# A fused stack of deformable convolution, selective scans and two attention layers on eight cores: Softplus from ScalarE's table, gated waits, reordered matmuls and matmuls of zeros in the attention layers

## The edit

The change has these parts:

- Mamba's step sizes are taken with one Softplus activation, which needs its own table load; the operations that made them before are gone from ScalarE and GpSimd. XM, the gates' activations, the Softplus, the copies of U for the last direction and of YK now stand together behind the decays of unit 5. DA has a ring of 6 buffers and not 4.
- GpSimd waits for the first split of B and C (`bc_first`) ahead of its step inputs; its gate operations have another order, and HCS, the sum of a unit's two products, is gone: TensorE sums unit 8 as it does the others.
- VectorE takes `high_part(1)` behind the inputs of unit 0.
- TensorE has the direct gather of tap 7 ahead of the matmul that adds YG, the hats of tap 8 in two parts at earlier places, and the projection matmuls of the step weights behind the last gather; the copy of their result on ScalarE stands behind X1. In the scan stage the Mamba matmuls stand behind the sums of unit 1, `spread_dt(2)` behind the sums of unit 0, `spread_u(3)` and `spread_dt(3)` behind those of unit 2. One matmul for F stands ahead of the wait for GM.
- In each attention layer three matmuls of a column of zeros (512 columns each) stand in TensorE's waits, two ahead of the first transposes and one between the images; one of the two behind the last gather is gone.

```diff
@@ -27,7 +27,7 @@
 DXZ = 18
-DA_RING = 4
+DA_RING = 6
 M_RING = 4
@@ -376,6 +372,7 @@
             pool.wait_ge(xc_ready, 1)
+            pool.wait_ge(bc_first, 1)
             step_inputs(0)
@@ -385,36 +382,22 @@
             pool.tensor_scalar(OM[:, :], TH[:, :], -0.5, 0.5, ALU.mult, ALU.add).then_inc(om_ready, 1)
-            pool.tensor_scalar(E0[:, :], TH[:, :], 0.5, 0.5, ALU.mult, ALU.add).then_inc(e0_ready, 1)
             pool.wait_ge(om_ready, 1)
             pool.tensor_scalar(SZB[:, :], SZO[:, :], col(LNB), 1.0, ALU.mult, ALU.mult).then_inc(gates_ready, 1)
-            pool.tensor_scalar(SZG[:, :], SZO[:, :], col(LNG), 1.0, ALU.mult, ALU.mult).then_inc(gates_ready, 1)
-            pool.wait_ge(szm_ready, 1)
-            pool.wait_ge(e0_ready, 1)
-            pool.tensor_tensor(SZME[:, :], SZM[:, :], E0[:, :], ALU.mult).then_inc(gates_ready, 1)
-            pool.wait_ge(dte_ready, 1)
-            pool.tensor_scalar(DTS[:, :], DTE[:, :], 1.0, 1.0, ALU.mult, ALU.add).then_inc(dts_ready, 1)
-            pool.wait_ge(dts_ready, 1)
-            pool.tensor_scalar(DTS[:, :], DTS[:, :], 1.0, -1.0, ALU.mult, ALU.add).then_inc(dts_ready, 1)
-            pool.wait_ge(dts_ready, 2)
-            pool.tensor_tensor(DTT[:, :], DTE[:, :], DTS[:, :], ALU.subtract).then_inc(dtt_ready, 1)
-            pool.wait_ge(dtt_ready, 1)
-            pool.wait_ge(dtr_ready, 1)
-            pool.tensor_tensor(DTT[:, :], DTT[:, :], DTR[:, :], ALU.add).then_inc(dtu_ready, 1)
-            pool.wait_ge(dtu_ready, 1)
-            third(MAMBA)
-            pool.wait_ge(dtl_ready, 1)
-            pool.tensor_tensor(DT[:, 2, :], DTT[:, :], DTL[:, :], ALU.add).then_inc(mdt_ready, 1)
+            pool.tensor_scalar(E0[:, :], TH[:, :], 0.5, 0.5, ALU.mult, ALU.add).then_inc(e0_ready, 1)
             pool.wait_ge(mdt_ready, 1)
             pool.wait_ge(um_ready, 1)
-            pool.wait_ge(hc_ready, SS_UNITS + 1)
-            pool.tensor_tensor(HCS[:, :], HC[:, SS_UNITS % 2, 0, :], HC[:, SS_UNITS % 2, 1, :], ALU.add).then_inc(hcs_ready, 1)
+            third(MAMBA)
+            pool.tensor_scalar(SZG[:, :], SZO[:, :], col(LNG), 1.0, ALU.mult, ALU.mult).then_inc(gates_ready, 1)
+            pool.wait_ge(szm_ready, 1)
+            pool.wait_ge(e0_ready, 1)
+            pool.wait_ge(gates_ready, 2)
+            pool.tensor_tensor(SZME[:, :], SZM[:, :], E0[:, :], ALU.mult).then_inc(gates_ready, 1)
@@ -489,13 +472,16 @@
+                if t == TURNED:
+                    pe.wait_ge(abs_ready, CHUNKS)
                 pe.wait_ge(m_ready, t + 1)
                             mm = pe.matmul(bank(B_X1)[at:at + C, 0:L], Z[:, b, ch, t * C:(t + 1) * C],
-                                           MB[:, t % M_RING, ch, b * L:(b + 1) * L], start=False,
+                                           MB[:, t % M_RING, ch, b * L:(b + 1) * L],
+                                           start=(t == TURNED and ch == 0),
                                            stop=(t == K2 - 1 and ch == NC2 - 1), skip_group_check=True)
@@ -552,22 +538,28 @@
             pe.wait_ge(z_ready, 2)
-            pe.wait_ge(ld_wide, 16)
             for t in range(K2):
                 else:
-                    if t == TURNED:
-                        step_weights()
-                        pe.wait_ge(yg_ready, 1)
-                        pe.wait_ge(abs_ready, CHUNKS)
-                        pe.matmul(bank(B_X1)[:, 0:L], WIDE[:, W_SUMCH, :], YG[:, :], start=True, stop=False,
-                                  skip_group_check=True)
                     gather_direct(t)
-                if t + 3 < K2:
+                if t == TURNED:
+                    pe.wait_ge(ld_wide, 16)
+                    pe.wait_ge(yg_ready, 1)
+                    pe.matmul(bank(B_X1)[:, 0:L], WIDE[:, W_SUMCH, :], YG[:, :], start=False, stop=False, skip_group_check=True)
+                if t + 3 < K2 - 1:
                     hats(t + 3)
-            keep_warm(2)
+                if t + 4 == K2 - 1:
+                    pe.wait_ge(hi_ready, K2)
+                    pe.wait_ge(lo_ready, K2)
+                    x_hats(K2 - 1)
+                if t == TURNED - 1:
+                    y_hats(K2 - 1)
+            step_weights()
+            keep_warm(1)
             pe.wait_ge(cw_ready, 2)
@@ -680,47 +672,41 @@
                     spread_b(n + 2)
+                if n == SS_UNITS:
+                    pe.wait_ge(sq_ready, 1)
+                    pe.wait_ge(da_ready, SS_UNITS)
+                    pe.matmul(bank(B_VAR)[:, 0:L], SMALLW[:, S_ONES, :], SQ[0:HALF, :], start=True, stop=True)\
+                        .then_inc(var_done, 1)
                 if n + 1 < UNITS:
                     spread_c(n + 1)
-                if n == 2:
+                if n == COL_UNITS:
+                    pe.wait_ge(dcenter_ready, 1)
+                    pe.wait_ge(yk_ready, 1)
+                    pe.matmul(bank(B_YS)[:, 0:L], DCENTER[:, :], XC[0:HALF, :], start=True, stop=False)
+                    pe.matmul(bank(B_YS)[:, 0:L], WIDE[:, W_ID, :], YK[:, :], start=False, stop=False)
+                sum_states(n)
+                if n == 0:
+                    mamba_conv(3)
+                    pe.matmul(bank(B_MIX)[:, L:2 * L], WIDE[:, W_MZ, :], XDWP[:, 3:3 + L], start=True, stop=True)\
+                        .then_inc(mix_done, 1)
+                    spread_u(2)
+                    spread_dt(2)
+                if n == 1:
                     pe.wait_ge(xm_ready, 1)
                     low_rank(NG, XM).then_inc(mdt_done, 1)
-                if n == SS_UNITS:
-                    pe.wait_ge(sq_ready, 1)
-                    pe.wait_ge(da_ready, SS_UNITS)
-                    pe.matmul(bank(B_VAR)[:, 0:L], SMALLW[:, S_ONES, :], SQ[0:HALF, :], start=True, stop=True)\
-                        .then_inc(var_done, 1)
-                    pe.wait_ge(hcs_ready, 1)
-                    pe.matmul(bank(B_YM)[:, 0:L], WIDE[:, W_SUMH, :], HCS[:, :], start=False, stop=False)\
-                        .then_inc(ysum_done, 1)
-                else:
-                    if n == COL_UNITS:
-                        pe.wait_ge(dcenter_ready, 1)
-                        pe.wait_ge(yk_ready, 1)
-                        pe.matmul(bank(B_YS)[:, 0:L], DCENTER[:, :], XC[0:HALF, :], start=True, stop=False)
-                        pe.matmul(bank(B_YS)[:, 0:L], WIDE[:, W_ID, :], YK[:, :], start=False, stop=False)
-                    sum_states(n)
-                if n == 0:
-                    mamba_conv(3)
-                    pe.matmul(bank(B_MIX)[:, L:2 * L], WIDE[:, W_MZ, :], XDWP[:, 3:3 + L], start=True, stop=True)\
-                        .then_inc(mix_done, 1)
-                    spread_u(2)
-                if n == 1:
-                    spread_dt(2)
-                if n == SS_UNITS - 5:
+                if n == 2:
                     spread_u(3)
                     pe.wait_ge(ld_att, 16)
-                    pe.wait_ge(ill_ready, 1)
+                    pe.wait_ge(sz_ready, 1)
                     for i in ((FOLD_OUT, FOLD_MOUT) if n == 2 else (FOLD_V,)):
@@ -758,10 +744,10 @@
             pe.matmul(qk, FW[:, FW_OUT:FW_OUT + P], G[:, :], start=False, stop=False)
+            pe.matmul(bank(B_F)[:, 0:L], SMALLW[:, S_OUTW, :], G[0:HALF, :], start=False, stop=False)
             pe.wait_ge(gm_ready, 1)
-            pe.matmul(bank(B_F)[:, 0:L], SMALLW[:, S_OUTW, :], G[0:HALF, :], start=False, stop=False)
             pe.matmul(bank(B_F)[:, 0:L], SMALLW[:, S_MOUTW, :], GM[0:HALF, :], start=False, stop=True)\
@@ -792,7 +778,10 @@
+                keep_warm(2, B_WARM_ATT)
                 for b in range(NB):
+                    if b:
+                        keep_warm(1, B_PT[1][0])
                     for ch in range(NC2):
@@ -883,9 +872,6 @@
-            act.wait_ge(wdt_done, 1)
-            act.activation(WDT[:, :, :], bank(B_WDT)[0:HALF, 0:3 * P].rearrange("p (i m) -> p i m", i=3), ACT.Copy)\
-                .then_inc(wdt_ready, 1)
             act.wait_ge(pads_zero, 2)
@@ -894,6 +880,10 @@
                                bias=BNT[rows, :], scale=BNS[rows, :]).then_inc(x1_ready, 1)
+            act.wait_ge(wdt_done, 1)
+            act.activation(WDT[:, :, :], bank(B_WDT)[0:HALF, 0:3 * P].rearrange("p (i m) -> p i m", i=3), ACT.Copy)\
+                .then_inc(wdt_ready, 1)
@@ -929,17 +919,32 @@
             for n in range(UNITS):
-                if n == SS_UNITS - 2:
-                    act.wait_ge(ysum_done, COL_UNITS)
-                    act.activation(YK[:, :].rearrange("p (h w) -> p w h", h=HH),
-                                   bank(B_YS)[:, 0:L].rearrange("p (w h) -> p w h", h=HH), ACT.Copy).then_inc(yk_ready, 1)
-                    keep_u(3)
                 decays(n)
                     act.activation(BC[:, SETS[2], :], bc_of(2), ACT.Copy).then_inc(bc_mhi, 1)
+                if n == 3:
+                    keep_u(2)
+                if n == DA_RING - 1:
+                    act.preload_act_table_set("silu_and_others")
```

(74 more changed lines are left out.)

## The program it belongs to

```python
# L0: deformable 3x3 convolution (9 taps, bilinear sampling), batch norm, SiLU
off = conv2d(x, offset_w) + offset_b
y = einsum('ncphw,ocp->nohw', bilinear_gather(x, positions(off)), deform_w)
x = silu((y - mean) * gamma * rsqrt(var + eps) + beta)
# L1: two selective scans, mixed by a gate
def _selective_scan(xs, dts, A, Bs, Cs, D):
    # h = h * exp(dt * A) + dt * B * x ;  y = sum_s(h * C) + D * x, over 256 steps, 8 states
    ...
# _ss2d: x @ in_w -> depthwise conv -> silu -> xproj -> dts = softplus(dt_w @ dtr + dt_b)
#        -> 4 directions of _selective_scan -> sum -> layer norm * silu(z) -> out_w
# _mamba: depthwise conv of x, then x @ in_w -> causal conv of 4 -> silu -> xproj
#        -> dts = softplus(dt_w @ dtr + dt_b) -> one _selective_scan -> * silu(z) -> out_w
E0 = sigmoid(einsum('bchw,oc->bohw', x, illum_w))
x = (1 - E0) * f_illum + E0 * f_refl + x
# L2, L3: attention over the 256 pixels, one head of 32 channels
q, k, v = wq @ x + bq, wk @ x + bk, wv @ x + bv
x = gamma * (v @ softmax(q^T k).T) + x        # L2 divides the scores by 256
```

## Where the time went without the edit

| | |
|---|---|
| time, median of 3 runs | 84.57 us (84.41 to 84.66) |
| the profiled execution's own time | 84.97 us |
| its span, slowest core | 83.2 us |
| spans of cores 0 to 7 | 82.7, 83.2, 81.8, 82.4, 82.7, 83.2, 82.4, 83.2 us |
| mean granted TensorE clock of cores 0 to 7 | 0.969, 0.979, 1.000, 0.979, 0.968, 0.979, 0.979, 0.979 |
| PE busy, matmuls | 72.5 us, 87% |
| DVE busy | 59.1 us, 71% |
| ACT busy | 46.4 us, 56% |
| POOL busy | 37.6 us, 45% |

### Its profile

One profiled execution on the slowest core, in us unless ns is written; L12 is line 12 of the kernel. 1 busy time (PEld: TensorE's weight loads), 2 busy tenths in 40 slices (PEclk: granted clock), 3 DMA queues, 4 the chain that ended last, 5 costly groups with the idle time before them and its releaser, 6 DMA issues.

```text
span 83.2 us, 1306 instructions; the slowest of 8 cores (81.8 to 83.2 us)
## 1 busy us (share of the span) xinstructions
PE 72.5 (87%) x432; PEld 43.5 (52%) x432; DVE 59.1 (71%) x110; ACT 46.4 (56%) x100; POOL 37.6 (45%) x54
## 2 busy tenths in 40 slices
PE   5989987599999999999888999999597998896760
PEld 2235852343546377676655676666253565564420
DVE  4347899055985067999999999994899439638730
ACT  2469799347354226996999867605514048526600
POOL 6000059874996033437139999999106002202300
PEclk9999999759999999999999999999999999999999
DMA  1889999500000000000000000000000000000001
GB/s 35 194 219 273 292 214 233 85 8 0 0 0 4 0 0 0 0 4 0 8 0 0 0 4 0 0 0 0 8 0 0 0 0 0 0 0 0 0 0 32
DMA packets 1942, 3.35 MB, mean 40 GB/s; under 512 B 688, under 2 KB 1488, under 8 KB 1808
## 3 DMA queue, kind: packets, MB, share of 16 engines
q1 hardware_dynamic: 1744, 3.22, 15.5%
q10 hardware_dynamic: 192, 0.06, 0.4%
HBM read 3.21 MB, written 0.07 MB: 39 GB/s over the span
## 4 chain that ended last, share of the span: by engine, by line
PE 33%; POOL 25%; DVE 15%; issue 12%; ACT 5%; DMA 5%; POOLq 1%; DVEq 0%; ACTq 0%
DMA COLS<-in_cols 5%; PE PSUM L508 5%; PE PSUM L480 4%; POOL BC L350 3%; PE PSUM L820 3%; PE PSUM L471 3%; PE PSUM L777 3%; POOL AB L317 2%; PE PSUM L497 2%; DVE MN L1170 2%; POOL DT L410 2%; POOL DTT L406 2%; POOL HCS L417 2%; PE PSUM L578 2%; POOL DTS L401 2%
## 5 line engine op out<-in xcount | busy, mean ns | idle before, releaser
L1064 DVE TENSOR_TENSOR MB<-PSUM,WX 128x1024 f32<-128x1024 f32 x9 | 11.0, 1225 | 4.0 <-PE PSUM L480 3.2
L1120 DVE TENSOR_TENSOR_SCAN HST<-DA,DBX 128x512 f32<-128x512 f32 x10 | 12.2, 1224 | 0.0
L618 PE MATMUL PSUM<-HC,WIDE 128*128 128x256 f32 x36 | 9.4, 382 | 0.0
L307 POOL TENSOR_TENSOR HS<-AB,HS 64x256 f16<-64x256 f32 x7 | 4.6, 671 | 9.5 <-DVE HS L1055 9.3
L854 ACT ACTIVATE WX<-PSUM 128x512 f32<-128x512 f32 x9 | 5.4, 597 | 5.8 <-PE PSUM L471 5.8
L596 PE MATMUL PSUM<-BC,SELBC 128*128 128x256 bf16 x40 | 6.7, 275 | 1.9 <-DVE DBX L1106 0.8
L1106 DVE TENSOR_TENSOR DBX<-PSUM,U 128x512 f32<-128x512 f32 x10 | 6.8, 678 | 1.8 <-POOL U L413 1.4
L422 POOL TENSOR_SCALAR PN<-PB,RC,COLS 128x256 f32<-128x256 f32 x4 | 2.2, 551 | 12.0 <-DVE RC L1176 12.0
L618 PEld LDWEIGHTS PSUM<-HC,WIDE 128*128 128x128 f32 x36 | 6.3, 190 | 1.0 <-issue 0.3
L924 ACT ACTIVATE DA<-PSUM,ANEG 128x255 f32<-128x255 f32 x16 | 6.5, 472 | 0.1
L480 PE MATMUL PSUM<-HS,SELXY 128*128 128x256 f16 x36 | 6.3, 306 | 0.0
(11 more groups left out here) (203 smaller groups left out, 162.5 us busy)
## 6 DMA issues: line engine op xcount, KB each, us to landing
WIDE<-in_wide SPq DMA_DIRECT2D x1, 1216.0 KB, 9.3
SMALLW<-in_small SPq DMA_DIRECT2D x1, 416.0 KB, 10.7
SELBC<-in_selbc SPq DMA_DIRECT2D x1, 256.0 KB, 11.1
FIRST<-in_first SPq DMA_DIRECT2D x1, 252.0 KB, 3.9
SELXY<-in_selxy SPq DMA_DIRECT2D x1, 192.0 KB, 4.8
SELPH<-in_selph SPq DMA_DIRECT2D x1, 192.0 KB, 4.9
ATT<-in_att SPq DMA_DIRECT2D x1, 192.0 KB, 10.9
EARLY<-in_early SPq DMA_DIRECT2D x1, 96.0 KB, 3.9
```

Of the source, the lines that this page charges most:

```text
L618: mm = pe.matmul(to, WIDE[:, W_SUMC if g < NG else W_SUMH, :], scan_order(HC[:, n % 2, j, :], g), start=(n == 0 and j == 0), stop=last)
L1064: dve.tensor_tensor(MB[:, t % M_RING, :, :], bank(HAT_BANKS[t % 2] + 1, 2).rearrange("p (c n) -> p c n", c=NC2), WX[:, t % 2, :].unsqueeze ...
L1120: dve.tensor_tensor_scan(HST[:, i, :, :].rearrange("p s n -> p (s n)"), DA[:, n % DA_RING, :, :].rearrange("p s n -> p (s n)"), DBX[:, i, ...
```

## Forecast, written ahead of the run

It took TensorE to bound the taps, VectorE the scans and a chain through all engines the tail. 84.57 - 0.8 - 0.3 - 0.1 - 1.0 gave about 82.4 us, range 81.0 to 83.7, with chance of faster 0.87.

## On the chip

Change in run time: +0.8%.

The changed kernel takes 85.27 us (median of 7), the kernel before 84.51 us in the same session. The ratio is 1.008, with a 95% interval of 1.0045 to 1.012: it is slower.

A forecast was written before the change was run, and what follows sets the result against it.

The forecast's parts named there:

- The fall of the clock: Scans: if XM's wait exceeds one unit's slack, clock halves, 20 or more matmuls double, zeros delay transposes: 85.3 us; slower 0.08.
- The wait for XM cancels the gain from Softplus: Scans: Softplus removes VectorE's 1.42 us wait, later XM puts the fifth scan 1.3 us later; together -0.1 us.
- 2.4 to 3.1 us: Scan stage: VectorE bounds it, with one scan every 2.4 to 3.1 us.
- The tail, 1.0 us sooner: Tail: without GpSimd's sum last sums end 0.8 us sooner, F's first matmul fills a wait; scores start 1.0 us sooner.
- The first scan 0.3 us sooner: Before the scans: GpSimd held until the first split is stored, VectorE's 32-row subtraction runs undisturbed; first scan 0.3 us sooner.
- The projection matmuls out of the tap stage, 0.8 us: Tap stage: projection matmuls leave the chain for the idle time behind the last gather, -0.8 us.
- The zeros in the attention layers, counted as nothing: Second attention layer: zeros may keep core 0's clock, but cores 5 and 7 lose theirs earlier; counted as nothing.

## Review

### Why the prediction was wrong

The measured outcome is slower, by 0.8% (85.27 us against 84.51). Its main cause is that ScalarE's Silu table and XM, Mamba's activated input, come 4.0 us later, behind the decays of units 4 and 5 (measured from X1, the activation that ends the convolution, XM started 17.9 us later on core 3, 13.9 us in the kernel before on core 7, and 14.2 us with that block alone moved back). All that TensorE does behind XM is late with it, and TensorE's wait of 2.0 us for it is followed by a granted clock of 0.66 from 45 to 50 us on seven of eight cores. With only that block put back behind the decays of unit 3, at the price of one more table load and all else as changed, the kernel took 82.49 us, 0.970 times before (0.963 to 0.977). So the rest of the change holds a gain of 3%, and this one move turns it into a loss.

- The fall of the clock. The prediction named it as the way to a slower kernel (85.3 us) and gave that side 0.08; it was the normal case. In the profiled execution the core whose clock held took 25.2 us from the first to the tenth scan and the seven others 26.8, 1.7 us more, and in every one of the seven executions at least four cores had a mean clock of 0.98 or less. With eight matmuls of zeros in the wait for XM no core of the profiled execution fell in the scans. That 85.3 us comes so near to the measured 85.27 is in part luck: it had 20 matmuls or more at half speed, where about eight were, and added zeros that stand in the way of the transposes, where those zeros alone, added to the kernel before, lengthened no stretch. That such a fall happens could have been read before: the trace of the kernel before shows a granted clock of 0.65 to 0.79 in the last 8 us on five cores, where TensorE waits for the shares between short bursts of work. The Trainium skill ("TensorE: Matmul & The Clock Gate", Part 1) says that the throttled clock is the default and that activity releases it. The traces agree: behind the 2 us without work the clock was 0.66 on seven cores, and with that time filled it was 1.00 on all eight.
- "The wait for XM cancels the gain from Softplus", -0.1 us. XM came about when it was forecast (17.9 us behind X1, where the forecast makes 18.2), and so did the fifth scan: 1.4 us later, where 1.3 was forecast. The rest of the term was wrong. The next step grew as well (3.07 to 3.49 us where the clock held), because its scan took 1.76 us instead of 1.24 beside a multiplication on GpSimd. The step at Mamba's first unit shrank by 1.03 us (3.85 to 2.82), not by 1.4, and stayed 0.5 us over an ordinary one, because the scan ahead of it took 1.72 us instead of 1.22, beside another such multiplication (both are shown below). Together +0.8 us, and not -0.1, before any fall of the clock. The prediction's "2.4 to 3.1 us" for a step between scans also left out this longest one of 3.85 us.
- The tail, 1.0 us sooner. It moved by 0.0: from the last scan to the second Q 11.59 us before and 11.61 after. The sum on GpSimd is gone, but the last sums end, and GM (the gated output of Mamba) is ready, only 0.34 us sooner (3.47 us behind the start of the last scan, 3.81 before), where 0.8 was forecast: TensorE has two sum matmuls more, and the product with C waits for the matmul of the variance. F's first matmul then stands ahead of the one with GM. It puts the first Q off by 0.70 us and gives back only 0.34 us behind it. The prediction saw that the wait was shorter and did not subtract: no wait was left there. With this move alone undone in that stretch it took 11.25 us.
- The first scan 0.3 us sooner. It came 0.25 us later behind X1 (9.43 us against 9.18). The 32-row subtraction did run undisturbed (0.42 us, 0.90 before), but then VectorE waited for TensorE's spread, and the copy that had stood in this time was now behind it. With the copy alone put back in this stretch it took 8.91 us. That is the gain forecast, though not its sum: the subtraction was 0.48 us shorter, and XK, the scans' activated input that it waits for, came 0.21 us later.
- The projection matmuls out of the tap stage, 0.8 us. That held: 15.8 to 15.9 us became 15.0 to 15.1. But the idle time behind the last gather didn't hold all of them: TensorE's first matmul on X1 now starts 0.89 us behind X1 (core 3), 0.71 before (core 7), which is most of XK's 0.21 us.
- The zeros in the attention layers, counted as nothing. They hold the clock of the second attention layer on all eight cores, and added alone to the kernel before they took it to 0.995 (0.991 to 1.000). The prediction left them out because the two slowest cores of the kernel before had lost their clock in the tap stage, where no matmul was added. That was read from one execution; which core falls there differs from one execution to the next.

What stays open: why a core falls in one execution and not in another, in the tap stage and in the scans. The same wait of 2.0 us was followed by a fall on seven cores of the kernel after, on three with the attention layers' zeros taken out, and on one with the copy and F's matmul put back. In these three executions X1 started at 25.67 to 26.01 us of the span on the eleven cores that fell, and at 26.14 us or later on the thirteen that held. No run was aimed at it.

### What to carry to other kernels

Before table loads are saved by putting activations together, look at the earliest result in the group: ask who waits for it, and what stands behind that wait in the other engine's order. Here the order with one load more took 82.49 us, against 85.27. An idle time of 2 us new to TensorE is to be priced twice, once as the wait and once as half-speed matmuls behind it. Here that second price, 1.7 us, fell on one to seven of the eight cores, and one is enough where the slowest core counts; matmuls of zeros in the wait remove the second price only. A move into "a wait" pays only if the wait is still there after the rest of the change.

### What the runs showed of the hardware

The clock fell behind a single idle time of 2.01 us. In the kernel after it fell on seven cores and held on core 1, which had the same order of work and the same idle time (2.02 us); with matmuls of zeros in it, it fell on none of eight.

VectorE's scan, 1.22 us in nearly every unit, took 1.75 and 1.72 us in two units after, and both times GpSimd had started a multiplication just before (0.06 and 0.09 us). Core 3 after:

```profile
47.05 0.72 POOL L393 TENSOR_TENSOR U<-DT,XM 128x256 f32<-128x256 f32 x1 [0.17 <-ACT DT L941]
47.11 1.75 DVE L1103 TENSOR_TENSOR_SCAN HST<-DA,DBX 128x512 f32<-128x512 f32 x1
...
57.02 0.72 POOL L400 TENSOR_TENSOR SZME<-SZM,E 128x256 f32<-128x256 f32 x1 [0.17 <-POOL SZG L396]
...
57.11 1.72 DVE L1103 TENSOR_TENSOR_SCAN HST<-DA,DBX 128x512 f32<-128x512 f32 x1
```

Core 7 of the kernel before had both start within 0.01 us, too close to say which came first, and there it was GpSimd's that was long:

```profile
53.37 1.74 POOL L406 TENSOR_TENSOR DTT<-DTT,DTR 128x256 f32<-128x256 f32 x1
53.38 1.22 DVE L1120 TENSOR_TENSOR_SCAN HST<-DA,DBX 128x512 f32<-128x512 f32 x1
```

The rows look as if one waits out the other: 0.72 and 1.72 us, or 1.22 and 1.74. The Trainium skill ("SBUF — State Buffer", SBUF: two separate sides) has the two engines share a pair of ports that one instruction holds to its end, if VectorE's has two inputs in SBUF, and the one that starts first has it. The rows agree with that as far as they go; no run was made for it.
